# Another split of the row maxima over the slots, and an earlier place for batch 3's query preparation

**Profiler page.** One profiled execution on the slowest core, in us unless ns is written; L12 is line 12 of the kernel. 1 busy time (PEld: TensorE's weight loads), 2 busy tenths in 40 slices (PEclk: granted clock), 3 DMA queues, 4 the chain that ended last, 5 costly groups with the idle time before them and its releaser, 6 DMA issues.

```text
span 212.8 us, 4751 instructions
## 1 busy us (share of the span) xinstructions
PE 168.2 (79%) x1764; PEld 128.9 (61%) x1765; DVE 143.8 (68%) x405; ACT 121.0 (57%) x210; POOL 99.1 (47%) x176
## 2 busy tenths in 40 slices
PE   0049557877999778896778789699996999978994
PEld 0037345554676355654546349588795787968993
DVE  4988999776498887872769686578475343855312
ACT  2599954765965986875983603663636545320220
POOL 7861013102649365467489405753257533650451
PEclk9999987999999999999999599999999999999998
DMA  6787999323000000500000000000100000000001
GB/s 180 215 288 226 121 106 112 42 60 145 3 0 2 5 0 3 202 0 8 0 0 3 5 3 0 2 2 3 32 25 0 3 25 25 3 0 25 31 0 49
DMA packets 6207, 10.39 MB, mean 49 GB/s; under 512 B 1670, under 2 KB 5158, under 8 KB 5801
## 3 DMA queue, kind: packets, MB, share of 16 engines
q1 hardware_dynamic: 5033, 9.04, 18.7%
q10 hardware_dynamic: 1088, 1.05, 1.6%
q0 software_dynamic: 64, 0.00, 0.1%
HBM read 6.75 MB, written 1.05 MB: 37 GB/s over the span
## 4 chain that ended last, share of the span: by engine, by line
PE 45%; DVE 28%; ACT 9%; issue 7%; POOL 5%; DMA 3%; SPq 1%; POOLq 0%; DVEq 0%; ACTq 0%
PE PS L1406 7%; PE PS L1399 5%; PE PS L1338 5%; DVE negm L937 4%; PE PS L1237 4%; PE PS L1324 3%; PE PS L1300 3%; DVE bn L738 2%; PE PS L1303 2%; PE PS L1264 2%; DMA x<-in_x 2%; DVE g_h L1029 2%; ACT xn L532 2%; DVE xb L967 2%; PE PS L1372 2%
## 5 line engine op out<-in xcount | busy, mean ns | idle before, releaser
L694 ACT ACTIVATE prob<-PS 128x384 f32<-128x384 f32 x64 | 28.1, 492 | 20.1 <-PE PS L1325 19.7
L515 POOL TENSOR_TENSOR g_l<-cx,g_h 128x256 fp32r<-128x256 f32 x32 | 23.6, 745 | 33.7 <-DVE g_h L1029 33.7
L937 DVE TENSOR_REDUCE negm<-PS 128x2 f32<-128x512 f32 (+1 forms) x48 | 31.9, 687 | 10.3 <-PE PS L1303 9.4
L397 POOL TENSOR_SCALAR_AFFINE_SELECT prob<-prob 128x256 f32<-128x256 f32 x64 | 25.3, 410 | 24.1 <-ACT prob L694 24.1
L711 ACT ACTIVATE cx<-PS 128x256 f32<-128x256 f32 x32 | 12.3, 385 | 38.1 <-PE PS L1399 27.1
L425 POOL TENSOR_TENSOR rstd<-vare,half_neg 128x2 f32<-128x2 f32 x16 | 11.2, 699 | 23.4 <-DVE vare L734 23.3
L1406 PE MATMUL PS<-W_h,g_h 128*128 128x256 f32 x64 | 19.9, 311 | 2.6 <-ACT cx L711 2.4
L1029 DVE CAST g_h<-cx 128x256 fp32r<-128x256 f32 x32 | 11.0, 350 | 14.7 <-ACT cx L711 14.4
L1300 PE MATMUL PS<-caus_b,ident_b 128*128 128x256 bf16 (+1 forms) x48 | 15.3, 319 | 4.8 <-DVE negm L937 3.7
L1399 PE MATMUL PS<-wT_h,W_h 128*128 128x256 f32 x64 | 17.9, 280 | 0.0
L1399 PE MATMUL PS<-wT_h,W_l 128*128 128x256 f32 x64 | 17.9, 280 | 0.0
(11 more groups left out here) (204 smaller groups left out, 475.6 us busy)
## 6 DMA issues: line engine op xcount, KB each, us to landing
swT_s<-in_swT SPq DMA_DIRECT2D x1, 2048.0 KB, 7.9
kst<-prob SPq DMA_DIRECT2D x4, 512.0 KB, 14.3
x<-in_W1T SPq DMA_DIRECT2D x1, 1024.0 KB, 4.8
x<-in_W2T SPq DMA_DIRECT2D x1, 1024.0 KB, 4.9
out<-x SPq DMA_DIRECT2D x8, 128.0 KB, 1.8
x<-in_x ACTq DMA_DIRECT2D x2, 256.0 KB, 4.5
x<-in_x SPq DMA_DIRECT2D x2, 256.0 KB, 4.1
cx<-in_ctx SPq DMA_DIRECT2D x2, 256.0 KB, 6.4
```

The lines of the kernel that those rows point to most:

```text
L397: return nc.gpsimd.affine_select(out=ap, in_=ap, pattern=pattern, base=base, channel_multiplier=mul, compare_op=op, fill=fill)
L515: nc.gpsimd.tensor_tensor(g_l[:, m, :], gT[:, n % 2, :], g_h[:, m, :].bitcast(F32), ALU.subtract).then_inc(g_low, 1)
L694: nc.scalar.activation(prob[:, u % NPROB, :], PS[:, 3 + u % 2, 0:S + P], ACT.Exp, scale=ATT_SCALE).then_inc(exp_done, 1)
L937: nc.vector.tensor_reduce(to, PS[:, n % 2, :].rearrange("p (h k) -> p h k", k=keys), AX.X, ALU.max, negate=True).then_inc(max_done, 1)
```

**Starting point.**

| | before |
|---|---|
| time, median of 3 runs | 216.13 us (213.45 to 217.89) |
| the profiled execution | 214.55 us, span 212.8 us |
| PE busy | 168.2 us (79%) |
| DVE busy | 143.8 us (68%) |
| ACT busy | 121.0 us (57%) |
| POOL busy | 99.1 us (47%) |
| granted TensorE clock, mean | 0.973 |

**Task.**

```python
x = x + tanh(g_xattn[0]) * fp8_matmul(layernorm(x), ctx)
x = x + tanh(g_ffn[0]) * routed_experts(layernorm(x))          # top 2 of 8
x = x + tanh(g_xattn[1]) * causal_attention(layernorm(x), ctx, ctx)
x = x + tanh(g_ffn[1]) * block_ffn(layernorm(x))
# block_ffn: h = gelu(x @ W1.T) * (token's top 4 of 16 blocks); y = h @ W2.T
```

**Patch.** The 48 units of row maxima are spread 12, 20, 12 and 4 over slots 0 to 3, where they were spread 12, 16, 14 and 6. Batch 3's middle and low query parts are made at step 14 of slot 1, and two of its four groups of transposes are at steps 19 and 20; all of these stood at the end of slot 1. The table of feed-forward blocks is built ahead of the slots, the inverse deviation of batch 0's last layer norm is computed at step 3 of slot 2, and W2's split runs at steps 7 to 15 of slot 2, where it ran at steps 1 to 9.

```diff
-ROW_STEPS = (range(12), [*range(12), *range(13, 17)], [*range(3, 11), *range(17, 23)], range(3, 9))
+ROW_STEPS = (range(12), [*range(12), *range(13, 21)], [*range(3, 7), *range(15, 23)], range(3, 7))
...
 # GpSimd
             query_low(2)
+            block_rows()
...
-                    if s == 2 and 2 <= i < 2 + M1:
-                        W2_rest(i - 2)
-                if s == 1:
-                    query_low(3)
-                    block_rows()
-                    inverse_std(3, 0)
+                    if s == 1 and i == 14:
+                        query_low(3)
+                    if s == 2 and i == 3:
+                        inverse_std(3, 0)
+                    if s == 2 and 8 <= i < 8 + M1:
+                        W2_rest(i - 8)
...
 # ScalarE
+                    if s == 1 and i == 14:
+                        query_middle(3)
...
-                    if s == 2 and i in (1, 3, 5, 7):
-                        second_weights(i // 2)
+                    if s == 2 and i in (7, 9, 11, 13):
+                        second_weights((i - 7) // 2)
...
                 if s == 1:
-                    query_middle(3)
                     for i in range(4):
                         query_copy(3, i)
...
 # TensorE
+                    if s == 1 and i in (19, 20):
+                        query_transposes(3, i - 19)
...
-                    if s == 1 and m < 4:
-                        query_transposes(3, m)
+                    if s == 1 and m < 2:
+                        query_transposes(3, m + 2)
```

**Estimate beforehand.** It took TensorE to bound slot 1's attention, VectorE slot 2's steps, with the hand-over at low load. Terms -2.5 + 2.5 - 1.4 - 1.5 - 0.8 = -3.7 us gave 212.5 us, range 209.5 to 216.3 us.

**Effect.** The edit cost 1.4% of the run time.

The changed kernel took 218.60 us (median of 4 runs, 217.94 to 220.13) against 215.47 us before (4 runs, 213.45 to 217.89). The ratio is 1.014, with a 95% interval of 1.009 to 1.019: slower, by about 3.1 us. Executions of the kernel before spread widely (213.4 to 218.3 us over all runs of this study), and each ratio given here leaves out the executions that are over 1.5% above the fastest of their kernel, so a ratio can lie above that of the two medians.

A forecast was written before the change was run, and what follows sets the result against it.

The forecast's parts named there:

- Slot 2 shorter by 1.4 us for two units fewer: Slot 2, taken as VectorE-bound: 12 units in place of 14, at 0.69 us each, save 1.4 us of VectorE.
- Hand-over -2.5 us: Slot 1 to slot 2: batch 3's middle and low query casts and two of four transposes made earlier, 2.5 us saved.
- slot 1's new units and casts +2.5 us: Slot 1's steps: four more units lose 2.0 us, the casts and transposes now there another 0.5 us.
- 1.5 us from GpSimd's work moved out of slot 2's opening: Block table off the hand-over, W2's subtractions no longer competing with slot 2's first masks: 1.5 us of stall regained.
- Slot 3 shorter by 0.8 us for two units fewer: Slot 3: two units fewer free 1.1 us of TensorE, of which 0.8 us should show.
- The named way to the other side: Slot 2's opening held by batch 0's last norm, hand-over gives nothing, slot 1 pays 2.5 us, masks late: 217.5 us.

**Why the prediction was wrong.**

Main cause: TensorE ran longer at the half clock, from slot 2 on, and this took more than the new order saved. Over the runs, the mean granted clock of the changed kernel was 0.930 to 0.942 and that of the kernel before had a median of 0.960; by the spans that is some 28 us at half speed against 17 us (in the two profiled executions 28.7 against 11.5 us). At 0.33 us for each such microsecond, as one kernel (the changed one with slot 2's units placed elsewhere) showed between its own executions, 11 us more come to about 3.6 us, an estimate; 3.1 us were measured. Idle matmuls, whose results nothing reads, brought the changed kernel from 218.6 to 214.1 us, its clock to 0.983, and below the 216.5 us that the kernel before took beside them. One piece of slot 2, the same work in the same order, took 9.41 us at the half clock and 7.35 us at the full one, with idle matmuls added to it.

- **The sum left the clock out; this is the step that failed.** The forecast was 212.5 us, 3.7 us less, from stretches that move or vanish, each at the price it had in the kernel before. It had a row before it with a granted clock of 0.84 for slot 2, and it spent no term on what the new order would do to that clock. In the changed kernel the stretch from 117 to 130 us ran at 0.50. The Trainium skill, in "TensorE: Matmul & The Clock Gate", Part 1, has the throttled state as the default one that activity releases, and has the point of change vary between runs of one kernel. The traces agree: with idle matmuls added the same 13 us went from a clock of 0.50 to 1.00, and the clock varied without a change of code (with the same program up to slot 2, two executions differed by 1.4 us at 85 us, with a clock of 1.00 and 0.57 shortly before, and one kernel's executions lay at 0.937 to 0.957).

- **Slot 2 shorter by 1.4 us for two units fewer, because VectorE (busy 17.8 of 22 us) is its limit: not so.** With the new split of the units put alone into the kernel before, slot 2 stayed at 20.3 us. VectorE is busy there on average, but the change took units out of the middle steps and put eight in a row at the end. In the changed kernel's timeline (start us, us, engine, line, operation, idle before) VectorE stands still for 3.2 us and then waits for TensorE again between the last units:

```profile
117.26 0.17 DVE L1002 FIND_INDEX8 r_idx<-r_top,cx 128x8 uint32<-128x16 f32 x1
120.66 0.69 DVE L940 TENSOR_REDUCE negm<-PS 128x4 f32<-128x512 f32 x1 [3.23 <-PE PS L1306]
...
125.79 1.38 DVE L940 TENSOR_REDUCE negm<-PS 128x2 f32<-128x512 f32 x2 [0.30 <-PE PS L1306]
127.46 0.69 DVE L940 TENSOR_REDUCE negm<-PS 128x2 f32<-128x512 f32 x1 [0.30 <-PE PS L1306]
```

  The time of two reductions, and more, became idle time. Most of this gap is the order's and not the clock's: it is still 2.4 us with idle matmuls and the full clock. With the same counts but four of the eight at steps 8 to 11, slot 2 took 16.6 us, 4.0 us less than in the changed kernel; yet that kernel's median was 217.05 us at a clock of 0.943, and in its profiled execution slot 3, partly at the half clock, was 0.6 us longer than the changed kernel's and 2.7 us longer than at the full clock. With idle matmuls in place the changed kernel's four last reductions follow each other without a gap, and slot 2 takes 18.7 us, 1.6 us less than in the kernel before:

```profile
123.98 2.73 DVE L940 TENSOR_REDUCE negm<-PS 128x2 f32<-128x512 f32 x4
```

- **Hand-over -2.5 us, slot 1's new units and casts +2.5 us: the two cancelled, as forecast** (slot 1 took 23.04 against 22.81 us), but both were smaller, so that is partly luck. The moved pieces, forecast at -2.5 and +0.5 us, gave 0.7 us by themselves; the four units, forecast at 2.0 us, cost 1.0 us with the split alone.

- **1.5 us from GpSimd's work moved out of slot 2's opening: oversized.** With the old split of the units and everything else changed, slot 2 was 0.55 us shorter. One gain was real and not listed: VectorE's cast of batch 2's maxima took 2.23 us at 115.54 us, beside a run of GpSimd subtractions and masks, in the kernel before. In the changed kernel it comes earlier, ahead of W2's subtractions, and takes 0.18 us:

```profile
110.91 0.18 DVE L946 CAST negp<-negm 128x32 bf16<-128x32 f32 x1
```

  Most of this is the split's: the cast took 0.26 us with the split alone and 0.73 us with the moved pieces alone. "SBUF — State Buffer" of the Trainium skill ("SBUF: two separate sides") states that GpSimd and some VectorE operations (those in a two-port mode, or with two inputs in SBUF) share one pair of SBUF ports as an exclusive lock, the later one blocking. The durations fit that, but no run here isolated it.

- **Slot 3 shorter by 0.8 us for two units fewer: only where the clock was not low.** It was 0.5 us shorter with the split alone and with idle matmuls in place, and 1.6 us longer in the changed kernel, whose first hidden matmuls and stretch from 140 to 144 us (clock 0.59) ran at half speed.

- **The named way to the other side** was late masks and a hand-over held by batch 0's last layer norm, 217.5 us. The time came out near it by luck. The chain at slot 2's opening does run through that layer norm, in both kernels, but the moves gave 0.7 us in slot 1 all the same, and with W2's subtractions late and the old split nothing was lost (215.4 us).

What stays open: which property of the new order makes the clock fall longer. It is not the empty middle of slot 2 alone, for with the units spread the clock was still at 0.943; and with the split alone, which places slot 2's units as the changed kernel does, the profiled execution had 0.87 over 117 to 130 us and not 0.50. And the clock is not all: the split alone lost time (ratio 1.018, four runs) at a clock of 0.9545, hardly under that of the kernel before beside it, and 1.0 us of it is slot 1's longer steps. Idle matmuls did not speed the old order (216.6 us, clock 0.976), and the kernel before took 213.4 to 216.0 us at one and the same clock of 0.965, so a mean clock by itself doesn't rank two different orders, and the 3.6 us above stay an estimate.

**What to carry to other kernels.**

Read the granted clock of each stretch before summing durations: where it is already below full speed, a new order can lengthen that stretch (here from 7 to 13 us) and lose more than it saves. A mean busy share over a stage doesn't say what the stage waits for: with the same number of units, slot 2 took 20.7 or 16.6 us by where they stood. When a reordering that should win loses, a few idle matmuls in its thin stretches are a cheap test of whether the clock took the gain, and here they were also the better kernel (214.1 against 216.5 us), while the same idle matmuls gave the old order nothing.

**What was not expected of the hardware.**

One program shows groups of times that go with its clock: ten executions of the changed kernel with slot 2's units spread fell at 214.3 to 215.6 us (clock 0.949 to 0.957) and at 217.0 to 218.0 us (0.937 to 0.943). And more work made it faster: idle matmuls added to the changed kernel raised TensorE's busy time only from 174.8 to 175.7 us, because the same real matmuls took less time at full clock (a unit's group of four 0.39 us where it had taken 0.63).
